# Window rows of the local attention: copied by ScalarE out of PSUM in place of DMAs between SBUF tiles

## The chip, the cores and the metric

The kernel runs on one core of a Trainium2 chip. The core has five engines with a queue of instructions each: PE (TensorE, matrix products), ACT (ScalarE), DVE (VectorE), POOL (GpSimd) and SP (SyncE, which here only starts DMAs). Engines wait for each other by semaphores. Matrix products write into PSUM, eight banks of 128 partitions x 512 floats; ACT and DVE read them there and write SBUF. The metric is device time in microseconds (us), lower is better.

## The reference

A sequence of 16 x 512 tokens of width 128 passes through four blocks, each with a residual and a layer norm. What counts here is the last one: a local attention of two layers with 8 heads of 64, in windows of 64 tokens, where each window attends to itself and to the window before it.

```python
for l in range(2):                       # x: 16 sequences x 512 tokens x 128
    h = shift_token(x)                   # upper 64 features come from the token before
    q, k, v = split(h @ wqkv[l], 3)      # 8 heads of 64 each
    q = l2norm(q) * q_scale[l];  k = l2norm(k) * k_scale[l]
    q, k = rotary_xpos(q, k)
    # window w of 64 tokens sees the keys and values of windows w-1 and w
    sim = 8 * q_w @ concat(k_{w-1}, k_w).T      # masked: later tokens, more than 64 back
    o = softmax(sim) @ concat(v_{w-1}, v_w)
    x = x + o @ wo[l]
    h = layernorm(shift_token(x)) * ln_g[l] + ln_b[l]
    a, g = split(h @ w1[l] + b1[l], 2)
    x = x + (a * gelu(g)) @ w2[l] + b2[l]
```

## The kernel before

The program is a row of phases; the one at issue is `l1_local`. For each of the two layers it runs a stage A (attention, `step_a`) and a stage B (feed-forward, `step_b`). Between stages and phases all engines meet.

**Stage A.** Work is cut into chunks of 128 tokens, that is, two windows. A sequence has four chunks, c = 0 to 3; 16 sequences make 64 chunks a layer, 128 in all. The order on each engine is written out by hand in `step_a`: step `at` works on chunk `at` and on the three (DVE: four) chunks before it, under the flags `now`, `one`, `two`, `three`. So in one step PE makes query, key and value products of chunk `at`, transposes queries and keys and makes half of the scores of chunk `at`-1, the rest of the scores and the first half of the value products of `at`-2, and the second half and the output projection of `at`-3. The loop `chunk_loop` has the four steps c = 0 to 3 in its body, so one pass is a group of four chunks.

**Banks.** Two of the eight are for products of queries and keys, two for scores, one for the weighted values (O). `MIX` is used three times a step: for the transposed queries (PE L835, copied by ACT at L951), for the transposed keys (L850, ACT L963) and for the value projection (L867, ACT L972). Each user waits until the one before has been copied. Bank 7 (`R0 + 1`) takes the transposed probabilities, first half of the heads (L846, copied at L960), then the second half (L876, copied at L945 of the next step).

**ACT in a step**, in this order: L945 second half of the probabilities of `at`-3; L938 four exponentials (`exps(0)`, each with a sum); L951 transposed queries; L955 and L957 squares of queries and keys; L960 first half of the probabilities; L963 transposed keys; L966 transposed output; L938 four exponentials (`exps(1)`); L972 the value copy into `vt`.

**DVE in a step**: L1045 sum of the rotated parts, L1050 residual, L1053 reciprocal, L1035 mask and maximum of the second half of the scores, in steps of c = 3 also the shifted tokens of the next sequence (L1014, L1015), then L1066 division of the output, L1026 and L1027 twice (rotation), L1076 sums of squares, L1035 for the first half of the scores.

**The windows.** The value product of a window pairs it with the window before it. The tokens of a chunk lie on 128 partitions; `vt[:, c]` holds their values, window 2c on partitions 0 to 63, window 2c+1 on 64 to 127, so `vt[:, c]` is the pair that window 2c+1 needs. The pair for window 2c is in a second tile, shifted by one window: partitions 0 to 63 of `vw[:, c]` hold window 2c-1 and 64 to 127 hold window 2c (`vw[0:64, 0]` is zero, for the first window). PE's product L820 takes `vw` for the first window of a chunk and `vt` for the second. Because this moves data between partitions, SP does it by DMA from `vt` (`move_windows`, L767 and L769), 64 partitions x 512 floats each: two a chunk, one where c = 3. SP waits for the value copy (`v_ev`, L764) and for the last reader of the tile (`pv_mm`, L766); PE waits for the DMA (`vw_in`, L859) ahead of the first half of the value products, two steps later.

Of the kernel before, what the change touches and what calls it, by code (L numbers as in the profile page):

```python
# [17 lines left out]
P = 128  # L18
B, T, D = 16, 512, 128
C = T // P  # L20
# [4 lines left out]
START = 4  # L25
# [11 lines left out]
def apart(eng, g):  # L37

    eng.sem_inc(g.passed, 1)
# [480 lines left out]
L_DEPTH, L_HEADS, L_DH, L_WIN = 2, 8, 64, 64  # L520
# [5 lines left out]
CHUNKS = B * C  # L526
# [7 lines left out]
def chunk_of(i, c, lag):  # L534

    d = c - lag
    return i + d // C, d % C
# [47 lines left out]
def l1_local(nc, ctx, g, w):  # L585
# [4 lines left out]
    def sem(name):  # L590
        return phase_semaphore(nc, g, "l1_" + name)

    xw, ident, bank = g.xw, g.ident, g.bank
# [24 lines left out]
    vt = sb("vt", [P, C, L_INNER])  # L618
    vw = sb("vw", [P, C, L_INNER])
# [40 lines left out]
    v_mm = sem("v_mm")  # L660
    sqq_done = sem("sqq_done")
    sqk_done = sem("sqk_done")
    rq_done = sem("rq_done")
    rk_done = sem("rk_done")
    vw_in = [sem("vw_in%d" % c) for c in range(C)]
    ss_done = sem("ss_done")
    sm_done = sem("sm_done")
    cl_done = sem("cl_done")
# [4 lines left out]
    tq_ev = sem("tq_ev")  # L673
    tk_mm = sem("tk_mm")
    tk_ev = sem("tk_ev")
    v_ev = sem("v_ev")
# [39 lines left out]
    def did(j):  # L716

        return j + (START + 1)

    def window_there(l, i, c):  # L720

        return (l * B + i + 1) * (32 if c else 16)

    def half_did(j, half):

# [6 lines left out]
    @block.sync  # L732
    def _(sp):
        sp.dma_start(tab0[:, :, :, :], w["tab"]).then_inc(cst_in, 16)
        sp.dma_start(band[:, :, :], w["band"]).then_inc(cst_in, 16)
        sp.wait_ge(rows_z, 1)
        for l in range(L_DEPTH):
            r = l * NR
            for k in range(HT):
                sp.dma_start(rows[r + k:r + k + 1, 0:widths(k)], w["b1"][l:l + 1, k * P:k * P + widths(k)]).then_inc(rows_in, 16)  # L740
                sp.dma_start(rows[r + 3 + k:r + 4 + k, 0:widths(k)],
                             w["b1"][l:l + 1, L_HID + k * P:L_HID + k * P + widths(k)]).then_inc(rows_in, 16)
            for k, name in enumerate(["b2", "ln_g", "ln_b"]):
                sp.dma_start(rows[r + 6 + k:r + 7 + k, :], w[name][l:l + 1, :]).then_inc(rows_in, 16)

        def load(l):
            sp.dma_start(w_qkv[:, :, :], w["wqkv"][bass.ds(l, 1), :, :].rearrange("l p (t n) -> p (l t) n", t=3)).then_inc(wa_in, 16)
            sp.dma_start(w_o[:, :, :], w["wo"][bass.ds(l, 1), :, :].rearrange("l (k p) n -> p (l k) n", p=P)).then_inc(wa_in, 16)
            sp.dma_start(qks[:, 0, :], w["q_scale"][bass.ds(l, 1), :].partition_broadcast(P)).then_inc(sc_in, 16)
            sp.dma_start(qks[:, 1, :], w["k_scale"][bass.ds(l, 1), :].partition_broadcast(P)).then_inc(sc_in, 16)  # L750

        def load_ff(l):
            sp.dma_start(w_1[:, :], w["w1"][bass.ds(l, 1), :, :].rearrange("l p n -> (l p) n")).then_inc(wb_in, 16)
            sp.dma_start(w_2[:, 0:2, :], w["w2"][bass.ds(l, 1), 0:2 * P, :].rearrange("l (k p) n -> p (l k) n", p=P)).then_inc(wb_in, 16)
            sp.dma_start(w_2[0:widths(2), 2, :], w["w2"][bass.ds(l, 1), 2 * P:L_HID, :].rearrange("l p n -> (l p) n")).then_inc(wb_in, 16)
        load(0)
        load_ff(0)

        def move_windows(l):
            base = l * CHUNKS  # L760
            with sp.Fori(0, B) as i:
                for c in range(C):
                    at = base + (i * C + c)
                    sp.wait_ge(v_ev, did(at))  # L764
                    apart(sp, g)
                    sp.wait_ge(pv_mm, did(at - 3))  # L766
                    sp.dma_start(vw[L_WIN:P, c, :], vt[0:L_WIN, c, :]).then_inc(vw_in[c], 16)  # L767
                    if c < C - 1:
                        sp.dma_start(vw[0:L_WIN, c + 1, :], vt[L_WIN:P, c, :]).then_inc(vw_in[c + 1], 16)  # L769
        move_windows(0)  # L770
        sp.wait_ge(res_done, CHUNKS + START)
        load(1)
        sp.wait_ge(f2_mm, B + 1)
        load_ff(1)
        move_windows(1)

    @block.tensor
    def _(pe):
# [10 lines left out]
        with pe.Fori(0, L_DEPTH) as l:  # L789
# [3 lines left out]
            def step_a(i, c):  # L793
# [3 lines left out]
                def transposes(bk, src, blocks):  # L797
                    for j, b in blocks:
                        mm = pe.transpose(bank[:, bk, j * P:(j + 1) * P], src(b), ident[:, :])
                    return mm  # L800
# [14 lines left out]
                def values(half, cc):  # L815
                    apart(pe, g)
                    for k in range(4):
                        h = slice((4 * half + k) * L_DH, (4 * half + k + 1) * L_DH)
                        for v, values_of in enumerate([vw, vt]):
                            mm = pe.matmul(bank[v * L_WIN:(v + 1) * L_WIN, O, h], pt[:, half, k, v * L_WIN:(v + 1) * L_WIN], values_of[:, cc, h],  # L820
                                           start=True, stop=True)
                    return mm
# [9 lines left out]
                if one:  # L832
                    pe.wait_ge(sm_done, did(at - 1))
                    pe.wait_ge(v_ev, did(at - 1))
                    transposes(MIX, lambda b: ra[:, 0, b * P:(b + 1) * P], [(b, b) for b in range(4)]).then_inc(tq_mm, 1)  # L835
                if three:
                    pe.wait_ge(pt_ev, half_did(at - 3, 1))
# [17 lines left out]
                if two:  # L855
                    pe.wait_ge(pt_ev, half_did(at - 2, 0))
                    pe.wait_ge(on_done, did(at - 3))
                    i2, c2 = chunk_of(i, c, 2)
                    pe.wait_ge(vw_in[c2], window_there(l, i2, c2))  # L859
                    values(0, c2)  # L860
                if one:
                    pe.wait_ge(tk_ev, did(at - 1))
                    pe.wait_ge(mhi_done, did(at - 2))
# [54 lines left out]

    @block.scalar
    def _(act):  # L920
        for x in (sqq_done, sqk_done, tq_ev, tk_ev, v_ev, elo_done, ehi_done, ot_ev, hn_done):
            act.sem_inc(x, START)
        act.sem_inc(pt_ev, 2 * START)
        act.sem_inc(gl_done, HT * START)
# [1 line left out]
        with act.Fori(0, L_DEPTH) as l:  # L926
# [4 lines left out]
            def step_a(i, c):  # L931
                at = base + (i * C + c)
                now, one, two, three = (chunk_range(i, c, k) for k in range(4))

                def exps(half):
                    cc = (c - 2) % C
                    for h in range(4 * half, 4 * half + 4):
                        a = act.activation(pb[:, c % 2, h, :], sm[:, h, :], ACT.Exp, bias=nmx[:, h:h + 1], scale=rs[:, cc, h:h + 1],  # L938
                                           accum_out=psum[:, c % 2, h:h + 1])
                    return a  # L940

                c1 = (c - 1) % C
                if three:
                    act.wait_ge(pt_mm, half_did(at - 3, 1))
                    act.copy(pt[:, 1, :, :], bank[:, R0 + 1, :].rearrange("p (h q) -> p h q", h=4)).then_inc(pt_ev, 1)  # L945
                if two:
                    act.wait_ge(nlo_done, did(at - 2))
                    exps(0).then_inc(elo_done, 1)
                if one:
                    act.wait_ge(tq_mm, did(at - 1))  # L950
                    act.copy(qT[:, :, :], bank[:, MIX, :].rearrange("p (a b) -> p a b", a=4)).then_inc(tq_ev, 1)  # L951
                if now:
                    act.wait_ge(q_mm, did(at))
                    act.wait_ge(ss_done, did(at - 1))
                    act.activation(sq[:, 0, :], bank[:, Q, :], ACT.Square).then_inc(sqq_done, 1)  # L955
                    act.wait_ge(k_mm, did(at))
                    act.activation(sq[:, 1, :], bank[:, K, :], ACT.Square).then_inc(sqk_done, 1)  # L957
                if two:
                    act.wait_ge(pt_mm, half_did(at - 2, 0))
                    act.copy(pt[:, 0, :, :], bank[:, R0 + 1, :].rearrange("p (h q) -> p h q", h=4)).then_inc(pt_ev, 1)  # L960
                if one:
                    act.wait_ge(tk_mm, did(at - 1))
                    act.copy(kT[:, :, L_WIN + c1 * P:L_WIN + (c1 + 1) * P], bank[:, MIX, :].rearrange("p (a b) -> p a b", a=4)).then_inc(tk_ev, 1)  # L963
                if three:
                    act.wait_ge(ot_mm, did(at - 3))
                    act.copy(oT[:, :, :], bank[:, R0, :].rearrange("p (a b) -> p a b", a=4)).then_inc(ot_ev, 1)  # L966
                if two:
                    act.wait_ge(n_done, did(at - 2))
                    exps(1).then_inc(ehi_done, 1)
                if now:  # L970
                    act.wait_ge(v_mm, did(at))
                    act.copy(vt[:, c, :], bank[:, MIX, :]).then_inc(v_ev, 1)  # L972

            chunk_loop(act, step_a, 3)
# [1328 lines left out]
```

## Time and profile before

| | before |
|---|---|
| time, median of three runs | 3857.49 us (3854.15 to 3861.77) |
| profiled execution, its own time | 3857.49 us |
| its span, first to last instruction | 3855.7 us |
| mean granted TensorE clock | 0.965 of full speed |
| busy: PE, DVE, ACT, POOL | 3526.2, 3220.6, 2885.9, 1838.3 us |
| first and last value copy L972 | 2376.9 and 3639.2 us, 128 of them |

The profile is of one execution. Its span is 1.8 us shorter than the time of that execution, which is the median. The page gives busy times of engines over the whole span; stage A of the two layers is read from stretches of it, here from 2400 to 2900 us, inside stage A of the first layer, and from one group of four chunks in it, from 2609 to 2644 us. Lines of the program are written L972; a tile's name in a row is cut of its number and prefix, so `l_vt` is `vt` and `l_pt` the copied probabilities; PEld are weight loads of PE.

### The profile page before, as it was taken

To read this page: it belongs to the slowest core of one execution; us is meant where nothing else is said; L and a number is where in the kernel's file an instruction comes from. 1 tells how busy PE (TensorE), PEld (TensorE's weight loads), DVE (VectorE), ACT (ScalarE), POOL (GpSimd) and SP (SyncE) were. 2 spreads that over 40 slices of the span, in tenths; PEclk is the share of its full clock that TensorE was granted. 3 is DMA by queue.
4 is the path that set the end of the run, shared out by engine and by line. 5 is a ranking of instruction groups with operands and counts; after the bars stand their busy time and mean duration, and the time that the engine had idled before them with its cause. 6 is when DMAs were issued, how large, how long until landed. Compare 5 with 4: busy or idle time off the path is not lost. (4 is left out here: it accounts for less than half of the span.)

```text
span 3855.7 us, 94996 instructions
## 1 busy us (share of the span) xinstructions
PE 3526.2 (91%) x25840; PEld 2446.5 (63%) x25841; DVE 3220.6 (84%) x10948; ACT 2885.9 (75%) x6075; POOL 1838.3 (48%) x2060
## 2 busy tenths in 40 slices
PE   7999859679999999999999985999998989999897
PEld 5777648545555555555555554777776567777755
DVE  6888556669898989898989976999996789999876
ACT  2333435589999999999999975999995479999834
POOL 2232347635444545454545545666662156566412
PEclk9999879889999999999999998999998989999998
DMA  1000111200000000000000001111110011111001
GB/s 33 10 11 10 48 65 50 77 12 2 7 2 7 3 6 3 6 3 6 3 6 3 3 1 35 28 27 28 26 26 22 0 31 26 26 27 29 21 0 44
DMA packets 75968, 74.49 MB, mean 19 GB/s; under 512 B 10973, under 2 KB 55074, under 8 KB 75682
## 3 DMA queue, kind: packets, MB, share of 16 engines
q1 hardware_dynamic: 71202, 63.43, 6.2%
q0 software_dynamic: 4608, 9.45, 0.9%
q14 instruction: 120, 0.98, 0.1%
q8 instruction: 38, 0.62, 0.1%
HBM read 30.38 MB, written 13.11 MB: 11 GB/s over the span
## 5 line engine op out<-in xcount | busy, mean ns | idle before, releaser
L270 PE MATMUL bank<-a_hid,a_w_f 128*128 128x512 f32 x1024 | 523.9, 594 | 0.0
L938 ACT ACTIVATE l_pb<-l_sm,l_nmx,l_rs 128x128 f32<-128x128 f32 x1024 | 494.3, 494 | 0.1
L380 ACT ACTIVATE a_hid<-bank,a_cols 128x512 f32<-128x512 f32 x512 | 347.2, 687 | 74.8 <-PE bank L46 73.8
L44 PE MATMUL bank<-a_x_lo,a_w_f_hi 128*128 128x512 f32 x512 | 343.1, 670 | 19.9 <-DVE a_x_lo L424 15.8
L416 DVE TENSOR_SCALAR a_xn<-bank,a_mv,a_rstd 128x128 f32<-128x128 f32 x1024 | 347.9, 403 | 15.2 <-POOL a_rstd L500 5.9
L500 POOL TENSOR_TENSOR a_rstd<-a_ve,a_mhalf 128x4 f32<-128x4 f32 x256 | 321.7, 1257 | 21.4
L498 POOL TENSOR_SCALAR a_ve<-a_mv 128x4 f32<-128x4 f32 x256 | 71.5, 279 | 447.2 <-DVE a_mv L75 447.2
L1035 DVE CUSTOM_DVE_ANT_0 l_sm<-bank,l_band 128x128 f32<-128x128 f32 x1024 | 233.9, 286 | 35.4 <-PE bank L810 33.7
L515 POOL TENSOR_TENSOR a_y<-a_att,xw_all 128x512 f32<-128x512 f32 x128 | 165.9, 1296 | 177.5 <-ACT a_att L398 177.5
L511 POOL TENSOR_TENSOR a_y<-a_ffo,xw_all 128x512 f32<-128x512 f32 x128 | 186.5, 1457 | 132.8 <-ACT a_ffo L386 132.7
L70 DVE BATCH_NORM_STATS2 a_st<-bank 128x6 f32<-128x128 f32 x1024 | 227.2, 284 | 21.6 <-PE bank L255 14.6
L270 PEld LDWEIGHTS bank<-a_hid,a_w_f 128*128 128x128 f32 x1024 | 174.9, 191 | 74.5 <-issue 62.4
L1186 POOL TENSOR_TENSOR l_rs<-l_ss,l_mhalf 128x8 f32<-128x8 f32 x128 | 212.7, 1662 | 10.6
L1176 POOL TENSOR_TENSOR l_rs<-l_ss,l_mhalf 128x8 f32<-128x8 f32 x128 | 210.5, 1645 | 0.0
L44 PE MATMUL bank<-l_w_qkv_lo,l_hs_hi 128*128 128x512 f32 x384 | 191.7, 499 | 20.5 <-POOL l_hs_lo L1164 20.5
L46 PE MATMUL bank<-a_x_hi,a_w_f_hi 128*128 128x512 f32 x512 | 203.1, 397 | 0.0
L938 ACT ACTIVATION_READ_ACCUMULATOR l_pb<-l_sm,l_nmx,l_rs 128x1 f32 x1024 | 202.4, 198 | 0.0
L45 PE MATMUL bank<-a_x_hi,a_w_f_lo 128*128 128x512 f32 x512 | 202.1, 395 | 0.0
L1184 POOL TENSOR_SCALAR l_ss<-l_ss 128x16 f32<-128x16 f32 x128 | 33.5, 262 | 345.5 <-DVE l_ss L1076 345.5
L44 PEld LDWEIGHTS bank<-a_x_lo,a_w_f_hi 128*128 128x128 f32 x512 | 97.0, 189 | 146.9 <-issue 140.9
L1026 DVE TENSOR_TENSOR l_ra<-bank,l_tab 128x512 f32<-128x512 f32 x256 | 175.1, 684 | 17.8 <-ACT l_sq L955 12.8
L347 ACT ACT_TABLE_LOAD x130 | 166.8, 1283 | 22.4 <-issue 12.1
(301 smaller groups left out, 11244.4 us busy)
## 6 DMA issues: line engine op xcount, KB each, us to landing
l_vw<-l_vt SPq DMA_DIRECT2D x224, 128.0 KB, 2.3
l_xt<-in_L_attn_hidden_states SPq DMA_DIRECT2D x64, 64.0 KB, 1.8
x_tok<-xw_all SPq DMA_DIRECT2D x16, 256.0 KB, 2.3
gn_y<-y_tok SPq DMA_DIRECT2D x16, 256.0 KB, 2.8
a_w_f<-in_L_attn_Wf SPq DMA_DIRECT2D x16, 256.0 KB, 2.7
out_x<-n_xn SPq DMA_DIRECT2D x16, 256.0 KB, 2.3
ex_w<-in_L_ffn_W SPq DMA_DIRECT2D x8, 256.0 KB, 4.3
l_w_qkv<-in_L_ffn_wqkv SPq DMA_DIRECT2D x2, 768.0 KB, 4.3
```

The costliest lines, as they stand in the source:

```text
L44: pe.matmul(out, lhs[0], rhs[1], start=True, stop=False)
L45: pe.matmul(out, lhs[1], rhs[0], start=False, stop=False)
L46: return pe.matmul(out, lhs[0], rhs[0], start=False, stop=True)
L70: last = dve.bn_stats(stats[:, c, :], x[:, c, :])
L270: return pe.matmul(bank[:, F, :], w_f2[:, f, :], hid[:, f, :], start=(f == 0), stop=(f == FT - 1))
L380: act.activation(hid[:, f, :], bank[:, H + f % 2, :], ACT.Gelu_apprx_tanh, bias=col_f1(b, f)).then_inc(h_done, 1)
L416: last = dve.tensor_scalar(dst[:, c, :], tiles(src)[:, c, :], mv[:, i, c, 0:1], rstd[:, i, c:c + 1], ALU.subtract, ALU.mult)
L500: pool.tensor_tensor(rstd[:, i, :], ve[:, i, :], mhalf[:, :], ALU.pow).then_inc(rs_s, 1)
L938: a = act.activation(pb[:, c % 2, h, :], sm[:, h, :], ACT.Exp, bias=nmx[:, h:h + 1], scale=rs[:, cc, h:h + 1], accum_out=psum[:, c % 2, h: ...
L1035: x = dve.tensor_tensor_reduce(sm[:, h, :], bank[:, S0 + r, k * P:(k + 1) * P], allowed, 1.0, MASKED * 2, ALU.add, ALU.max, mx[:, h:h + 1])
L1176: pool.tensor_tensor(rs[:, c1, 0:L_HEADS], ss[:, 0:L_HEADS], mhalf[:, 0:L_HEADS], ALU.pow).then_inc(rs_done, 1)
L1186: pool.tensor_tensor(rs[:, c, L_HEADS:], ss[:, L_HEADS:], mhalf[:, 0:L_HEADS], ALU.pow).then_inc(rsk_done, 1)
```

## The change

SP no longer moves the windows. ACT copies the value product twice more out of the bank `MIX`, each time onto the other 64 partitions: the lower window of a chunk ahead of the value copy at the end of a step, the upper window (where c < 3) at the start of the next step, ahead of L945. The counter `vw_done` takes the place of `vw_in`, and PE waits for it ahead of the transposes of the rotated queries into `MIX` (L835), not ahead of the value products any more.

```diff
--- before.py
+++ after.py
@@ -662,7 +662,7 @@
     sqk_done = sem("sqk_done")
     rq_done = sem("rq_done")
     rk_done = sem("rk_done")
-    vw_in = [sem("vw_in%d" % c) for c in range(C)]
+    vw_done = sem("vw_done")
     ss_done = sem("ss_done")
     sm_done = sem("sm_done")
     cl_done = sem("cl_done")
@@ -717,9 +717,9 @@
 
         return j + (START + 1)
 
-    def window_there(l, i, c):
-
-        return (l * B + i + 1) * (32 if c else 16)
+    def windows_moved(l, i, c):
+
+        return (l * B + i) * (C - 1) + (min(c + 1, C - 1) + START)
 
     def half_did(j, half):
 
@@ -755,24 +755,10 @@
             sp.dma_start(w_2[0:widths(2), 2, :], w["w2"][bass.ds(l, 1), 2 * P:L_HID, :].rearrange("l p n -> (l p) n")).then_inc(wb_in, 16)
         load(0)
         load_ff(0)
-
-        def move_windows(l):
-            base = l * CHUNKS
-            with sp.Fori(0, B) as i:
-                for c in range(C):
-                    at = base + (i * C + c)
-                    sp.wait_ge(v_ev, did(at))
-                    apart(sp, g)
-                    sp.wait_ge(pv_mm, did(at - 3))
-                    sp.dma_start(vw[L_WIN:P, c, :], vt[0:L_WIN, c, :]).then_inc(vw_in[c], 16)
-                    if c < C - 1:
-                        sp.dma_start(vw[0:L_WIN, c + 1, :], vt[L_WIN:P, c, :]).then_inc(vw_in[c + 1], 16)
-        move_windows(0)
         sp.wait_ge(res_done, CHUNKS + START)
         load(1)
         sp.wait_ge(f2_mm, B + 1)
         load_ff(1)
-        move_windows(1)
 
     @block.tensor
     def _(pe):
@@ -832,6 +818,7 @@
                 if one:
                     pe.wait_ge(sm_done, did(at - 1))
                     pe.wait_ge(v_ev, did(at - 1))
+                    pe.wait_ge(vw_done, windows_moved(l, *chunk_of(i, c, 1)))
                     transposes(MIX, lambda b: ra[:, 0, b * P:(b + 1) * P], [(b, b) for b in range(4)]).then_inc(tq_mm, 1)
                 if three:
                     pe.wait_ge(pt_ev, half_did(at - 3, 1))
@@ -855,9 +842,7 @@
                 if two:
                     pe.wait_ge(pt_ev, half_did(at - 2, 0))
                     pe.wait_ge(on_done, did(at - 3))
-                    i2, c2 = chunk_of(i, c, 2)
-                    pe.wait_ge(vw_in[c2], window_there(l, i2, c2))
-                    values(0, c2)
+                    values(0, (c - 2) % C)
                 if one:
                     pe.wait_ge(tk_ev, did(at - 1))
                     pe.wait_ge(mhi_done, did(at - 2))
@@ -918,7 +903,7 @@
 
     @block.scalar
     def _(act):
-        for x in (sqq_done, sqk_done, tq_ev, tk_ev, v_ev, elo_done, ehi_done, ot_ev, hn_done):
+        for x in (sqq_done, sqk_done, tq_ev, tk_ev, v_ev, vw_done, elo_done, ehi_done, ot_ev, hn_done):
             act.sem_inc(x, START)
         act.sem_inc(pt_ev, 2 * START)
         act.sem_inc(gl_done, HT * START)
@@ -939,7 +924,11 @@
                                            accum_out=psum[:, c % 2, h:h + 1])
                     return a
 
-                c1 = (c - 1) % C
+                if one:
+                    c1 = (c - 1) % C
+                    act.wait_ge(v_mm, did(at - 1))
+                    if c1 < C - 1:
+                        act.copy(vw[0:L_WIN, c1 + 1, :], bank[L_WIN:P, MIX, :]).then_inc(vw_done, 1)
                 if three:
                     act.wait_ge(pt_mm, half_did(at - 3, 1))
                     act.copy(pt[:, 1, :, :], bank[:, R0 + 1, :].rearrange("p (h q) -> p h q", h=4)).then_inc(pt_ev, 1)
@@ -969,6 +958,7 @@
                     exps(1).then_inc(ehi_done, 1)
                 if now:
                     act.wait_ge(v_mm, did(at))
+                    act.copy(vw[L_WIN:P, c, :], bank[0:L_WIN, MIX, :])
                     act.copy(vt[:, c, :], bank[:, MIX, :]).then_inc(v_ev, 1)
 
             chunk_loop(act, step_a, 3)
```

ACT's queue around the end of a step, in the body of the loop of stage A: `l_pb` are the exponentials, `l_vt` the values, `l_pt` the second half of the transposed probabilities. Before:

```order
L963 COPY l_kT<-bank 128x4x128
L965 REGISTER_ALU
L966 COPY l_oT<-bank 128x512
L938 ACTIVATE l_pb,l_psum<-l_sm,l_nmx,l_rs 128x128 x4
L972 COPY l_vt<-bank 128x512
L944 ISA
L945 COPY l_pt<-bank 128x512
L947 REGISTER_ALU
L938 ACTIVATE l_pb,l_psum<-l_sm,l_nmx,l_rs 128x128 x4
```

The same place after the change, where the step that begins is one of c = 1, 2 or 3; L923, L952, L955 and L934 are the old L938, L963, L966 and L945:

```order
L952 COPY l_kT<-bank 128x4x128
L954 REGISTER_ALU
L955 COPY l_oT<-bank 128x512
L923 ACTIVATE l_pb,l_psum<-l_sm,l_nmx,l_rs 128x128 x4
L961 COPY l_vw<-bank 64x512
L962 COPY l_vt<-bank 128x512
L929 ISA
L931 COPY l_vw<-bank 64x512
L933 ISA
L934 COPY l_pt<-bank 128x512
L936 REGISTER_ALU
L923 ACTIVATE l_pb,l_psum<-l_sm,l_nmx,l_rs 128x128 x4
```

Two copies of 64x512 have come in, one on each side of the value copy, and one instruction that waits (L929). A step of c = 0 has the first of them only.

SP's queue in the same loop before, one pass of it, of which nothing is left after the change:

```order
L767 DMA l_vw<-l_vt 64x512
L769 DMA l_vw<-l_vt 64x512
L764 REGISTER_ALU
L766 REGISTER_ALU
L767 DMA l_vw<-l_vt 64x512
L769 DMA l_vw<-l_vt 64x512
L764 REGISTER_ALU
L766 REGISTER_ALU
L767 DMA l_vw<-l_vt 64x512
L769 DMA l_vw<-l_vt 64x512
L764 REGISTER_ALU
L767 DMA l_vw<-l_vt 64x512
```

What SP still does in this phase is to load weights; those of the second layer wait for the end of the first layer's chunks, as before.

## Rows read from the trace of the kernel before

**Rows 1.** Busy us of PE, PEld, DVE, ACT, POOL; clock, DMA share, GB/s.
```profile
2400.00:2900.00 500.00, 485.03 (x5898) 387.40 (x5897) 471.50 (x1599) 461.18 (x1400) 305.70 (x351) 1.00 0.12 27
```

**Rows 2.** Waits, 2400 to 2900 us: total us, times, longest.
```profile
ACT l_pt L945 <- PE bank L799: 26.5, 58, 0.6
...
DVE l_sm L1035 <- PE bank L810: 10.8, 29, 0.6
```

**Rows 3.** ACT in time, one group: start, duration, instruction [idle before, releaser].
```profile
2609.07 0.57 ACT L972 COPY l_vt<-bank 128x512 f32<-128x512 f32 x1
2610.12 0.59 ACT L945 COPY l_pt<-bank 128x512 f32<-128x512 f32 x1 [0.48 <-PE bank L799]
...
2614.31 0.60 ACT L957 ACTIVATE l_sq<-bank 128x512 f32<-128x512 f32 x1 [0.43 <-PE bank L46]
2614.80 0.58 ACT L960 COPY l_pt<-bank 128x512 f32<-128x512 f32 x1
...
2618.15 0.58 ACT L972 COPY l_vt<-bank 128x512 f32<-128x512 f32 x1
2619.24 0.59 ACT L945 COPY l_pt<-bank 128x512 f32<-128x512 f32 x1 [0.52 <-PE bank L799]
...
2623.15 0.58 ACT L960 COPY l_pt<-bank 128x512 f32<-128x512 f32 x1
...
2626.49 0.59 ACT L972 COPY l_vt<-bank 128x512 f32<-128x512 f32 x1
2627.43 0.59 ACT L945 COPY l_pt<-bank 128x512 f32<-128x512 f32 x1 [0.35 <-PE bank L799]
...
2631.38 0.58 ACT L960 COPY l_pt<-bank 128x512 f32<-128x512 f32 x1
...
2634.72 0.58 ACT L972 COPY l_vt<-bank 128x512 f32<-128x512 f32 x1
2635.77 0.59 ACT L945 COPY l_pt<-bank 128x512 f32<-128x512 f32 x1 [0.47 <-PE bank L799]
...
2641.02 0.59 ACT L966 COPY l_oT<-bank 128x512 f32<-128x512 f32 x1 [0.28 <-PE bank L799]
...
2643.42 0.57 ACT L972 COPY l_vt<-bank 128x512 f32<-128x512 f32 x1
```

**Rows 4.** DVE in time, the same group.
```profile
2620.80 0.29 DVE L1035 CUSTOM_DVE_ANT_0 l_sm<-bank,l_band 128x128 f32<-128x128 f32 x1 [0.52 <-PE bank L810]
...
2628.98 0.29 DVE L1035 CUSTOM_DVE_ANT_0 l_sm<-bank,l_band 128x128 f32<-128x128 f32 x1
...
2637.32 0.29 DVE L1035 CUSTOM_DVE_ANT_0 l_sm<-bank,l_band 128x128 f32<-128x128 f32 x1 [0.19 <-PE bank L810]
...
2638.61 0.42 DVE L1014 COPY l_y<-xw_all 64x512 f32 x1 [0.17 <-issue]
```

**Rows 5.** DMA issues: KB each, median us to landing.
```profile
l_vw<-l_vt SPq DMA_DIRECT2D x224, 128.0 KB, 2.3
```

**Rows 6.** PE and its weight loads in time, the same group.
```profile
2615.66 0.13 PEld L820 LDWEIGHTS bank<-l_vw,l_pt 128*64 128x64 f32 x1 [0.32 <-issue]
...
2620.45 0.66 PE L799 MATMUL bank<-ident_sb,l_ra 128*128 128x128 f32 x4
...
2623.86 0.13 PEld L820 LDWEIGHTS bank<-l_vw,l_pt 128*64 128x64 f32 x1 [0.17 <-issue]
...
2632.18 0.13 PEld L820 LDWEIGHTS bank<-l_vw,l_pt 128*64 128x64 f32 x1 [0.26 <-issue]
```

**Rows 7.** Instructions by line and form, ACT, whole span: busy us, mean ns.
```profile
L985 ACT ACTIVATE l_gl<-bank,l_cols 128x512 f32<-128x512 f32 x64 | 44.2, 690 | 102.2 <-PE bank L46 100.6 <-DVE l_hm L1133 1.6
...
L992 ACT ACTIVATE l_hn_hi<-bank,l_cols 128x512 fp32r<-128x512 f32 x32 | 24.9, 778 | 50.7 <-PE bank L903 50.7
...
L985 ACT ACTIVATE l_gl<-bank,l_cols 85x512 f32<-85x512 f32 x32 | 21.9, 684 | 22.6 <-PE bank L46 22.6
...
L1466 ACT COPY l_xs<-bank 128x128 f32<-128x128 f32 x64 | 17.0, 266 | 136.2 <-PE bank L1393 136.2
```

## The prediction

> **What bounds the kernel now.** I read the busy time of one stretch first, then the waits there, then three engines in order of time. The change touches only the attention stage of the last layer pair, whose 128 chunks (64 in each of two layers) run as 32 groups of four, one group to a sequence. Inside the first of its two stretches no engine is idle for long [rows 1]: of 500 us PE is busy 485, DVE 471.5, ACT 461.2. The reader is to see that ACT, which gets all the new work, has only 39 us of room in 500, or 7.8%.
>
> Here the Trainium skill ("Trainium Kernel Development and Optimization", Performance Expectations) calls matmul busy time a bad metric and weight-load busy time a good one. The trace agrees: weight loads are busy 387 us of 500 [rows 1], so PE's 485 does not make it the bound.
>
> The waits say where the room lies [rows 2]. 26.5 us of ACT's 39 stand before one instruction, the copy L945 of the second half of the transposed probabilities, 58 times, once a chunk; the releaser is PE. DVE waits for PE's scores, 10.8 us in half of the chunks. So ACT, PE and DVE pass the lead to each other.
>
> The order in time shows how [rows 3]. A chunk on ACT goes from L945 to the value copy L972; I call the start of L972 t0. From L945 to L972 it takes 2619.24 to 2626.49 = 7.25 us in c=1, 7.29 in c=2, 7.65 in c=3 and 8.03 in c=0. From t0 to the next L945 it takes 1.09, 0.94, 1.05 and 1.05. A group is 2609.07 to 2643.42 = 34.35 us. In c=1 and c=2 ACT has no wait but the one before L945. In c=3 it waits 0.28 before L966, in c=0 0.43 before L957 and some 0.35 more in small pieces (8.03 against 7.25): that is DVE, which prepares the next sequence's shifted tokens in c=3 (2638.61 in this group [rows 4]; by this the value copies at 2609.07 and 2643.42 are those of c=3) and is late from there on.
>
> The wait before L945 is a round trip. PE transposes the exponentials that ACT finishes just before t0, and ACT copies the result about 1.05 us after t0. Of that ACT uses one copy; the rest, 0.35 to 0.52 us, is idle. This is the cover that the new copies get.
>
> **The change, part by part.**
>
> Removed: 224 DMAs on SP, 128 KB and 2.3 us to landing each [rows 5]. The value copy of a c=3 chunk starts at 2609.07 and its windows are first read by PE at 2623.86, two chunks on [rows 3, 6]: 14.8 us for a transfer of 2.3. Nothing waits for these DMAs, so I take the gain as 0. It is bounded by rival C below. SP's later weight loads wait for the end of the layer's chunks as before.
>
> Added: 128 copies of 64x512 at t0, ahead of the value copy, and 96 of 64x512 behind it, before L945: two in three steps of a group, one in the fourth (the step of c=0, which follows a c=3 chunk, has no upper half). No 64-partition instruction of ACT is in the trace. The nearest rows: a 128x512 Gelu takes 690 ns and an 85x512 one 684 [rows 7], so a third fewer partitions save nothing; the value copy itself, 128x512 from the same bank, takes 0.58 us [rows 3]. From below a 128x128 copy takes 266 ns, if rows counted like columns; from above the dearest 128x512 ACT pass takes 778 [rows 7]. I take the 128x512 copy, since the columns are the same. What counts in a queue of copies is the distance between starts: L957 at 2614.31, L960 at 2614.80, 0.49 us [rows 3]. The same 0.1 of overlap makes some 0.17 of the cheap end and 0.68 of the dear end (estimates).
>
> The Trainium skill ("ScalarE: Activation LUTs", What ACT_TABLE_LOAD costs) prices an ACTIVATE with immediate operands by its free size alone, 186 ns + 0.833 ns per element, less 93 ns of overlap back to back. That is 0.52 us for these copies, by which the sum below would be 35 us in place of 29.
>
> From t0 to L945 the time on ACT becomes three starts, 1.47 us, in c=1, c=2 and c=3. Without the upper copy it is 0.98, and PE's 1.05 still decides, so c=0 starts unchanged. Against today that is +0.38 in c=1 (1.09), +0.53 in c=2 (0.94), +0.42 in c=3 (1.05).
>
> Does this pass on? Behind L945 on ACT stand the exponentials, two squares and L960, the copy of the first half. PE's next product of probabilities and values needs L960, and it starts as that copy ends: copy end 2623.73, weight load 2623.86 in c=1; 2631.96 and 2632.18 in c=2 [rows 3, 6]. So PE has no slack there. Behind that product on PE stand the scores, the value projection, the output projection and the next chunk's scores, for which DVE waits 0.52 us in c=1 and 0.19 in c=3; in c=2 it starts them at 2628.98, with no wait shown [rows 4]. So the delays of c=1 and c=2, 0.91 us together, reach DVE's chain at the start of c=3. There DVE is the late one. ACT's own further 0.42 falls into the 0.28 that it waits before L966, and the 0.14 left falls into its waits in c=0. So a group grows by 0.38 + 0.53 = 0.91 us, to 35.26.
>
> Moved: PE's wait for the windows goes from the product to the transposes of the rotated queries, which reuse the bank. They start at 2620.45, 2.30 after t0 [rows 6]. The upper copy would end about 3 x 0.49 + 0.1 = 1.57 after t0, so 0.7 us is left and the new wait costs 0. Queued behind it on PE would be the whole chunk; that price is in rival B. The register and wait instructions that come with the copies I take at 0, since an added wait stands before L960 today and the start distance is 0.49 all the same.
>
> Sum: 32 groups x 0.91 = 29 us. The profiled execution took 3857.5 us with a span of 3855.7; it is the median of the three runs, so the forecast is 3886.6, taken as 3886 us, 0.75% slower.
>
> **The rivals.**
>
> A. The delay stays on ACT: DVE and PE keep their time, and the group is bounded by ACT's own queue. That is 4 x 7.25 + 3 x 1.47 + 1.05 = 34.46 us against 34.35, +3.5 us in all, 3861. For it: DVE waits for PE in half of the chunks only, so it has room in others [rows 2]. Against it: the product that starts as L960 ends. It decides if PE can run the product of c=1 and c=2 at its present time, that is, if L960 is not what it waits for. Parts of the 0.91 could get lost the same way.
>
> B. The copies cost more, at worst like the dearest pass: 0.68 between starts. Then c=1 and c=2 grow by 0.95 + 1.10 = 2.05. In c=3 ACT would need 7.65 - 0.28 + 2.04 = 9.41 from one t0 to the next, 0.71 over today's 8.70, which c=0's waits may take. This gives 66 to 88 us, 3923 to 3946. From 0.68 on the bank hand-over (3 x 0.68 + 0.1 + some 0.16 for the signal = 2.30) becomes a wait of PE as well. For it: writes that cross partitions on ACT stand in no row. Against it: both half-height bounds are about columns, and they lie below.
>
> C. Faster: the stall before PE's product is partly the wait for the windows that goes. It is 0.32 in c=0 and 0.26 in c=2 against 0.17 in c=1 [rows 6], so 0.15 + 0.09 = 0.24 us a group, 7.7 in all, 3850, if the added copies also stay in cover (at 0.17 between starts they would: 0.17 + 0.49 + 0.17 = 0.83 < 0.94). It decides from a landing later than some 14 us. Against it: 2.3 us [rows 5].
>
> **How the numbers follow.** The forecast has 0.62: it rests on copies like any other and on a hand-over that the rows show without slack. A has 0.15, B 0.16, C 0.07. The forecast's own range is 0.5 to 1.25 us a group, 3873 to 3897. The range takes in A (3861) and the cheaper part of B: 3860 to 3918, which leaves out C and B's dear half. About 0.2% (7.7 us) is what a measurement here can tell from no change. Faster is C, 0.07. Same is most of A, 0.11. Slower is the rest, 0.82.
>
> **What would show it.** Right: a group of about 35.3 us in the order of time; ACT busy about 97% in the same stretch; the wait before the second-half copy gone in three of four chunks; copies of 64x512 near 0.58 us, 0.49 apart; PE idle longer before its product of values, DVE before its scores; the transposes of the rotated queries not released by ACT. A shows as a group near 34.4 with DVE's waits unchanged. B shows as longer copies or PE waiting for ACT at those transposes. It is wrong if PE's product starts on time although ACT's copy is late, or if the group does not grow.

## The result, and the profile after

The change made the kernel 1.5% slower, which is twice what was forecast.

| | before | after |
|---|---|---|
| time, median | 3859.63 us (4 runs) | 3918.76 us (4 runs, 3917.24 to 3920.04) |
| ratio to before, 95% interval | | 1.0153 [1.0141, 1.0167] |
| span of the profiled execution | 3855.7 us | 3916.2 us |
| busy: PE, DVE, ACT, POOL | 3526.2, 3220.6, 2885.9, 1838.3 | 3563.2, 3222.2, 3013.2, 1838.5 us |

That is 59 us more, or 1.85 us for each of the 32 groups of four chunks; the forecast was 29 us and 0.91. The time lies 0.8 us above the range's 3918.

Line numbers have moved: the value copy L972 is L962 after, the copy of the second half of the probabilities L945 is L934, the first half L960 is L949, the key squares L957 are L946, the query squares L955 are L944, PE's product of values L820 is L806, the transposes helper L799 is L785, the scores L810 are L796, the exponentials L938 are L923. On DVE the rotation L1026 is L1016, mask and maximum L1035 are L1025. The lower window is copied at L961, the upper at L931.

Busy time in the same 500 us, columns as in [rows 1]:

```profile
2400.00:2900.00 500.00, 473.02 (x5589) 363.64 (x5580) 447.64 (x1525) 491.69 (x1425) 291.43 (x333) 1.00 0.00 0
```

ACT went from 461 to 492 us of 500, with 8 us of room left; PE and DVE fell, by 12 and 24 us. The waits of that stretch (total us, times, longest), which answer to [rows 2]:

```profile
DVE l_ra L1016 <- ACT l_sq L944: 29.0, 27, 1.1
...
PEld bank L785 <- ACT l_pb L923: 20.3, 40, 0.6
...
PE bank L806 <- ACT l_pt L949: 15.5, 41, 0.4
PEld bank L785 <- ACT l_vw L931: 12.9, 42, 0.8
...
DVE l_sm L1025 <- PE bank L796: 4.7, 13, 0.4
ACT l_sq L946 <- PE bank L46: 4.2, 13, 0.3
```

Before, ACT waited 26.5 us for PE ahead of L945. That row is gone. PE and DVE now wait for ACT, in four places, and ACT for hardly anything: 4.2 us, once a group. DVE's longest wait is now for ACT's query squares, 29.0 us, twice a group; its wait for PE's scores fell from 10.8 to 4.7 us. One group on ACT in time, which answers to [rows 3]:

```profile
2623.94 0.51 ACT L923 ACTIVATE l_pb<-l_sm,l_nmx,l_rs 128x128 f32<-128x128 f32 x1
...
2624.56 0.58 ACT L961 COPY l_vw<-bank 64x512 f32<-64x512 f32 x1
2625.15 0.59 ACT L962 COPY l_vt<-bank 128x512 f32<-128x512 f32 x1
2625.63 0.59 ACT L934 COPY l_pt<-bank 128x512 f32<-128x512 f32 x1
...
2629.44 0.60 ACT L946 ACTIVATE l_sq<-bank 128x512 f32<-128x512 f32 x1 [0.34 <-PE bank L46]
...
2633.41 0.58 ACT L961 COPY l_vw<-bank 64x512 f32<-64x512 f32 x1
2634.00 0.59 ACT L962 COPY l_vt<-bank 128x512 f32<-128x512 f32 x1
2634.61 0.58 ACT L931 COPY l_vw<-bank 64x512 f32<-64x512 f32 x1
2635.22 0.59 ACT L934 COPY l_pt<-bank 128x512 f32<-128x512 f32 x1
...
2642.54 0.58 ACT L961 COPY l_vw<-bank 64x512 f32<-64x512 f32 x1
...
2651.68 0.58 ACT L961 COPY l_vw<-bank 64x512 f32<-64x512 f32 x1
...
2660.81 0.58 ACT L961 COPY l_vw<-bank 64x512 f32<-64x512 f32 x1
```

The reader is to see two things. A copy of 64x512 takes 0.58 us, as expected, but its neighbours do not start 0.49 apart: from the lower copy to the value copy it is 0.59, to the upper copy 0.61, to L934 another 0.61. Only where no added copy is at either end (2625.15 to 2625.63) is it 0.48. And the group, from one c=3 chunk to the next, is 2624.56 to 2660.81 = 36.25 us. By steps, from one t0 (now the start of the lower copy) to the next:

| step | before | after | difference |
|---|---|---|---|
| c=0 | 9.08 | 8.85 | -0.23 |
| c=1 | 8.34 | 9.13 | +0.79 |
| c=2 | 8.23 | 9.14 | +0.91 |
| c=3 | 8.70 | 9.13 | +0.43 |
| group | 34.35 | 36.25 | +1.90 |

32 times 1.90 is 60.8 us; the spans differ by 60.5. In c=1, c=2 and c=3 ACT has no wait left, so its own queue sets these three steps.

### The profile page after: what moved, and what is told of

Its sections match the earlier page's. It is cut to its first block and busy times, and to the rows that moved or that the text cites. A ratio compares the mean times of both kernels' runs of the same rounds, so it can differ in the third digit from the quotient of the medians.

```text
span 3916.2 us, 94480 instructions
## 1 busy us (share of the span) xinstructions
PE 3563.2 (91%) x25840; PEld 2440.1 (62%) x25841; DVE 3222.2 (82%) x10948; ACT 3013.2 (77%) x6299; POOL 1838.5 (47%) x2060
## 5 line engine op out<-in xcount | busy, mean ns | idle before, releaser
L923 ACT ACTIVATE l_pb<-l_sm,l_nmx,l_rs 128x128 f32<-128x128 f32 x1024 | 495.9, 499 | 0.0
L1025 DVE CUSTOM_DVE_ANT_0 l_sm<-bank,l_band 128x128 f32<-128x128 f32 x1024 | 234.0, 286 | 22.0 <-PE bank L796 21.2
L1016 DVE TENSOR_TENSOR l_ra<-bank,l_tab 128x512 f32<-128x512 f32 x256 | 175.5, 686 | 84.2 <-ACT l_sq L944 81.2
L923 ACT ACTIVATION_READ_ACCUMULATOR l_pb<-l_sm,l_nmx,l_rs 128x1 f32 x1024 | 207.6, 203 | 0.0
L806 PE MATMUL bank<-l_vw,l_pt 128*64 128x64 f32 x2048 | 170.4, 226 | 38.9 <-ACT l_pt L949 37.1
L806 PEld LDWEIGHTS bank<-l_vw,l_pt 128*64 128x64 f32 x2048 | 138.4, 137 | 85.9 <-issue 85.9
```

The lines of the kernel that those rows point to most:

```text
L1025: x = dve.tensor_tensor_reduce(sm[:, h, :], bank[:, S0 + r, k * P:(k + 1) * P], allowed, 1.0, MASKED * 2, ALU.add, ALU.max, mx[:, h:h + 1])
```

## The experiments

Three theories stood after the result. Theory 1: ACT's queue is the bound of the whole group after the change, and the forecast was short because the copies lie further apart than 0.49 us. Theory 2: the same, but their place (all read one bank) keeps them apart. Theory 3: PE's new wait for the upper copy (12.9 us in 500) sets the time. Each time stands beside runs of the kernel before on the same chip.

**Copies of 128 rows.**

```diff
-act.copy(vw[0:L_WIN, c1 + 1, :], bank[L_WIN:P, MIX, :]).then_inc(vw_done, 1)
+act.copy(vw[:, c1 + 1, :], bank[:, MIX, :]).then_inc(vw_done, 1)
...
-act.copy(vw[L_WIN:P, c, :], bank[0:L_WIN, MIX, :])
+act.copy(vw[:, c, :], bank[:, MIX, :])
```

> The changed kernel with both added copies on all 128 partitions in place of 64 (128x512, from the whole bank, not moved between partitions), so the window tile holds the wrong windows; the count, place and columns of the copies are as in the changed kernel. Theory 1: after the change ACT's queue alone sets the group of four chunks (36.25 us in the trace after), and the size was missed because a copy of 64 partitions starts its neighbours 0.60 us apart where the forecast took 0.49. Then starts come back to 0.49, the three steps with two copies lose 0.34 us each and the fourth 0.1, 1.1 us a group, 35 us in all: about 3884 us. Theory 2: the place of the copies (all reading the bank that the value copy reads) keeps them 0.60 apart: 3919 us. Theory 3: PE's wait for the upper copy at the transposes of the rotated queries sets the time, and shorter queues on ACT bring that forward too: between the two, with PE still waiting for the upper copy and ACT with new idle time.

Measured: 3882.36 us against 3858.23, ratio 1.0064 [1.0048, 1.0081], as theory 1 expected. ACT in time:

```profile
2621.65 0.49 ACT L923 ACTIVATE l_pb<-l_sm,l_nmx,l_rs 128x128 f32<-128x128 f32 x1
...
2622.13 0.58 ACT L961 COPY l_vw<-bank 128x512 f32<-128x512 f32 x1
2622.59 0.61 ACT L962 COPY l_vt<-bank 128x512 f32<-128x512 f32 x1
2623.07 0.62 ACT L931 COPY l_vw<-bank 128x512 f32<-128x512 f32 x1
2623.55 0.62 ACT L934 COPY l_pt<-bank 128x512 f32<-128x512 f32 x1
...
2630.72 0.63 ACT L961 COPY l_vw<-bank 128x512 f32<-128x512 f32 x1
```

Twice the data, and the starts are 0.46 to 0.48 apart. Same place, same bank: theory 2 is out. This kernel has what the forecast had in its sum, copies as close as any other, and it costs 24 us over the kernel before (19 to 31 by the interval) where the forecast said 29. The other 35 of the 59 us are what the wider distance costs.

**Copies that stay on their partitions.**

```diff
-act.copy(vw[0:L_WIN, c1 + 1, :], bank[L_WIN:P, MIX, :]).then_inc(vw_done, 1)
+act.copy(vw[L_WIN:P, c1 + 1, :], bank[L_WIN:P, MIX, :]).then_inc(vw_done, 1)
...
-act.copy(vw[L_WIN:P, c, :], bank[0:L_WIN, MIX, :])
+act.copy(vw[0:L_WIN, c, :], bank[0:L_WIN, MIX, :])
```

A third edit sets the whole window tile to zero once, at the start.

> The changed kernel with both added copies of 64x512 kept on the partitions that they read (no move between partitions), so the window tile holds the wrong windows; the window tile is set to zero once at the start (some 2 us). If moving the data to other partitions is what costs the overlap of the copies, starts are 0.49 apart and the time is near 3884 us. If the number of partitions (64 against the neighbours' 128) is what costs it, starts stay 0.60 apart and the time near 3919 us. Theory 3 (PE's wait for the upper copy) says nothing on the distance and expects 3919 us.

Measured: 3894.36 us, ratio 1.0099 [1.0082, 1.0116]: between the two. ACT in time:

```profile
2608.08 0.59 ACT L961 COPY l_vw<-bank 64x512 f32<-64x512 f32 x1
2608.55 0.60 ACT L962 COPY l_vt<-bank 128x512 f32<-128x512 f32 x1
2609.18 0.58 ACT L931 COPY l_vw<-bank 64x512 f32<-64x512 f32 x1
2609.78 0.58 ACT L934 COPY l_pt<-bank 128x512 f32<-128x512 f32 x1
```

Neither expectation was right, and the rows say why. The lower copy, on partitions 0 to 63 throughout, is 0.47 from the value copy: 64 partitions alone lose nothing. The upper copy, on 64 to 127 throughout, is 0.63 and 0.60 from its neighbours: it loses without any move. What the lossy copies have in common is a first partition of 64, on the reading or the writing side, beside a neighbour that starts at 0.

**Pairs of half copies**, which go between the same partitions one behind the other.

```diff
-act.copy(vw[L_WIN:P, c, :], bank[0:L_WIN, MIX, :])
+act.copy(vw[L_WIN:P, c, 0:L_INNER // 2], bank[0:L_WIN, MIX, 0:L_INNER // 2])
+act.copy(vw[L_WIN:P, c, L_INNER // 2:], bank[0:L_WIN, MIX, L_INNER // 2:])
```

The upper copy likewise.

> The changed kernel with each added copy of 64x512 made as two of 64x256, one behind the other, so two copies in a row go between the same partitions. What the first runs left open is why a copy that reads or writes from partition 64 on starts 0.59 to 0.62 us from its neighbours, where copies from partition 0 on start 0.47 apart. If the first partition has to change between two instructions for that loss, the two halves of a pair start about 0.47 - 0.21 = 0.26 us apart (0.21 is 256 columns less, by 128x128 at 266 ns and 128x512 at 580) and only the pair's ends lose 0.12 to 0.14. If such a copy overlaps with nothing at all, the halves of a pair start 0.38 or more apart. The time goes up either way, by 7 x 0.26 = 1.8 us a group or by 7 x 0.38 = 2.7 less 7 x 0.21 = 1.5 saved in the copies: 3930 to 3960 us.

Measured: 3927.0 us against 3859.23. That is 3 us under the range expected, but from one run only, so the distances count here and not the time. ACT in time:

```profile
2608.09 0.36 ACT L962 COPY l_vw<-bank 64x256 f32<-64x256 f32 x1
2608.35 0.37 ACT L963 COPY l_vw<-bank 64x256 f32<-64x256 f32 x1
2608.73 0.59 ACT L964 COPY l_vt<-bank 128x512 f32<-128x512 f32 x1
2609.34 0.37 ACT L931 COPY l_vw<-bank 64x256 f32<-64x256 f32 x1
2609.61 0.37 ACT L932 COPY l_vw<-bank 64x256 f32<-64x256 f32 x1
2610.01 0.59 ACT L935 COPY l_pt<-bank 128x512 f32<-128x512 f32 x1
```

Inside a pair the starts are 0.26 and 0.27 apart, the expected 0.26; from the pair to its neighbour 0.38 and 0.40. So a copy from or to partition 64 overlaps with another of its kind. The loss of 0.11 to 0.14 us falls where the first partition changes.

**Lower copy behind the value copy.** Then the two copies with a 64 in them are neighbours, and three places change in place of four.

```diff
-act.copy(vw[L_WIN:P, c, :], bank[0:L_WIN, MIX, :])
-act.copy(vt[:, c, :], bank[:, MIX, :]).then_inc(v_ev, 1)
+act.copy(vt[:, c, :], bank[:, MIX, :])
+act.copy(vw[L_WIN:P, c, :], bank[0:L_WIN, MIX, :]).then_inc(v_ev, 1)
```

> The changed kernel with the lower copy behind the value copy in place of ahead of it, so in three of four steps the two copies that start at partition 64 (one writes there, one reads there) follow each other: three places with a loss in place of four. Theory 1 (ACT's queue sets the time, each such place costs 0.12 to 0.14 us): 3 x 0.13 = 0.4 us a group less, 12 us, 3906 us. If the time is set elsewhere: 3919 us.

Measured: 3903.71 us, ratio 1.0112 [1.0095, 1.0129]: 15 us under the changed kernel, 12 expected. ACT in time:

```profile
2611.78 0.59 ACT L961 COPY l_vt<-bank 128x512 f32<-128x512 f32 x1
2612.39 0.58 ACT L962 COPY l_vw<-bank 64x512 f32<-64x512 f32 x1
2612.99 0.58 ACT L931 COPY l_vw<-bank 64x512 f32<-64x512 f32 x1
2613.60 0.59 ACT L934 COPY l_pt<-bank 128x512 f32<-128x512 f32 x1
```

The two sit 0.60 apart here, for one writes at 64 and reads at 0, the other the reverse: the change counts once between them.

**One part of the change: the lower copy alone.** The kernel before with the lower copy on ACT:

```diff
-sp.dma_start(vw[L_WIN:P, c, :], vt[0:L_WIN, c, :]).then_inc(vw_in[c], 16)
+sp.dma_start(vspare[L_WIN:P, c, :], vt[0:L_WIN, c, :]).then_inc(vw_in[c], 16)
...
+act.copy(vw[L_WIN:P, c, :], bank[0:L_WIN, MIX, :])
 act.copy(vt[:, c, :], bank[:, MIX, :]).then_inc(v_ev, 1)
```

> The kernel before with one part of the change: ACT makes the copy of the lower window ahead of the value copy; the upper window goes by DMA as before, and the DMA of the lower window still runs, into a spare tile. Theory 1: from t0 to the copy of the second half of the probabilities ACT then needs 0.60 + 0.48 = 1.08 us, which PE's round trip of 1.05 covers but for the step of c=2 (0.94 before): at most 0.3 us a group, 3860 to 3870 us. So the upper copies, which stand in no idle time, make most of the 59 us. If it is rather the number of added copies that counts (0.49 to 0.60 us each, with the whole queue of ACT as the bound), four of seven copies cost 34 us: 3893 us.

Measured: 3864.58 us, ratio 1.0017 [1.0007, 1.0026], some 6 us. So 128 of the 224 copies cost a tenth of the whole. They fit the idle time of the round trip: from t0 to the copy of the second half it takes 1.07 us in this trace, where the kernel before took 0.94 to 1.09, and the row of ACT's wait ahead of that copy is gone. The 96 upper ones, behind them, make the rest; no run has the upper ones alone. It is not the number of copies that counts but what stands beyond the cover.

**The upper copy out of SBUF**, which frees the bank earlier.

```diff
-pe.wait_ge(vw_done, windows_moved(l, *chunk_of(i, c, 1)))      # PE, ahead of the transposes
...
+pe.wait_ge(vw_done, windows_moved(l, *chunk_of(i, c, 2)))      # PE, ahead of the products
...
-act.wait_ge(v_mm, did(at - 1))                                 # ACT
+act.wait_ge(v_ev, did(at - 1))
...
-act.copy(vw[0:L_WIN, c1 + 1, :], bank[L_WIN:P, MIX, :]).then_inc(vw_done, 1)
+act.copy(vw[0:L_WIN, c1 + 1, :], vt[L_WIN:P, c1, :]).then_inc(vw_done, 1)
```

> The changed kernel with the upper window copied out of the value tile in SBUF in place of the bank, so PE's transposes of the rotated queries no longer wait for that copy (PE waits for it at the value products, two steps later); the copies and their places on ACT stay. Theory 1 (ACT's queue is the bound): no gain, 3919 us, or some 4 us more as a copy out of SBUF is 40 ns longer (618 against 580 ns in the trace before). Theory 3 (the wait for the upper copy, 12.9 us in 500 on PE, is on the path): up to 0.31 us in three of four steps, 0.9 us a group, 29 us less: 3890 us.

Measured: 3918.8 us, ratio 1.0157 [1.014, 1.0174]; the changed kernel has 3918.76. In its waits PE's row on the upper copy is gone, and another stands in its place:

```profile
PEld bank L785 <- ACT l_pb L923: 22.2, 42, 0.6
...
PE bank L806 <- ACT l_pt L949: 17.5, 42, 0.6
PEld bank L785 <- DVE l_ra L1035: 15.4, 56, 0.7
```

Theory 3 expected 29 us less, so it is out. That the two times are equal is luck in part. In one group the step of c=0 takes 8.69 us where the changed kernel has 8.85, and ACT's wait ahead of the key squares has left the list; the other three steps take 9.17 to 9.18 where it has 9.13 or 9.14. So a small part of PE's wait may have been on the path, some 5 us in all, and the copy out of SBUF, 0.62 us long, took as much. ACT in time shows one thing more:

```profile
2615.61 0.59 ACT L962 COPY l_vt<-bank 128x512 f32<-128x512 f32 x1
2616.23 0.62 ACT L931 COPY l_vw<-l_vt 64x512 f32<-64x512 f32 x1
2616.76 0.57 ACT L934 COPY l_pt<-bank 128x512 f32<-128x512 f32 x1
2617.36 0.49 ACT L923 ACTIVATE l_pb<-l_sm,l_nmx,l_rs 128x128 f32<-128x128 f32 x1
```

The copy L934, which reads PSUM, starts 0.53 behind the copy out of SBUF: no loss. The loss comes one place later, 0.60 from L934 to the exponential, where it is 0.48 when no upper copy stands ahead. The exponential is the next to read SBUF.

**The shifted tokens on POOL**, in both kernels. DVE's two copies in the steps of c=3 go to POOL, ahead of its own use of them.

```diff
-if c == C - 1 and chunk_range(i, c, -1):          # DVE
-    dve.wait_ge(hs_done, did(at))
-    apart(dve, g)
-    shifted_tokens(i + 1)
...
+pool.wait_ge(rs_done, did(at - 1))                # POOL, where c == C - 1
+apart(pool, g)
+pool.tensor_copy(y[0:64, :], xw[0:64, i + 1, :])
+pool.tensor_copy(y[64:P, 1:T], xw[64:P, i + 1, 0:T - 1]).then_inc(ys_done, 1)
```

> The kernel before, with the shifted tokens of the next sequence (two DVE copies of 64x512 in the steps of c=3, 0.9 us a group) copied by POOL. It tests the reading of the trace before on which the forecast rests: that DVE is late in c=3 and that the waits of ACT in c=3 and c=0 (0.28 and 0.78 us) come from it. If so, DVE loses 0.9 us a group and the group falls towards ACT's own 33.2 us (4 x 7.25 + 4 x 1.05): 0.5 to 1.1 us a group, 16 to 35 us less, 3823 to 3842 us. If PE sets those steps, no change, 3858 us.

> The changed kernel with the same move of the shifted tokens from DVE to POOL. Theory 1 (after the change ACT's queue sets the whole group): only ACT's one wait, 0.34 us ahead of the key squares in c=0, can go: at most 11 us less, 3908 to 3919 us, so the distance to the kernel before with the same move grows to 70 us or more. The forecast's picture (DVE still sets c=3 and c=0 after the change) expects the same gain as in the kernel before: 3884 to 3903 us.

Measured: the kernel before with this move takes 3831.63 us, ratio 0.9932 [0.9916, 0.9949], faster than either kernel by more than the noise. In one group the step of c=3 falls from 8.70 to 8.29 us and that of c=0 from 9.08 to 8.63, while c=1 and c=2 stay, so the kernel before was indeed held up by DVE there. The changed kernel with it takes 3921.3 us, ratio 1.0161 [1.0144, 1.0178]: no gain. Busy time in the stretch, first of the kernel before with the move:

```profile
2400.00:2900.00 500.00, 495.05 (x6045) 397.79 (x6045) 472.01 (x1614) 468.94 (x1436) 332.15 (x389) 1.00 0.12 28
```

then of the changed kernel with it:

```profile
2400.00:2900.00 500.00, 473.18 (x5581) 364.17 (x5582) 436.46 (x1498) 491.62 (x1421) 308.70 (x361) 1.00 0.00 0
```

The same 0.9 us of work taken off DVE is worth 28 us where DVE is late and nothing where ACT is: there DVE just waits more (436 us busy against 448). ACT's busy time, 491.6, does not move. This is the plainest evidence that the bound changed engines.

## Why the prediction was wrong

- **Removing the DMAs gains nothing.** Nothing speaks against it, but no run took the DMAs away alone: the 128-row kernel, which has none, costs 24 us, and the forecast's 29 lies inside its interval. Rival C did not come.
- **The price of the added copies. This step failed.** The forecast took the duration of a copy by its columns, and that held: 64x512 takes 579 to 583 ns. But the sum went by the distance between starts, 0.49, read between two 128-row copies that both start at partition 0, and it was carried over to copies that start or end at 64. Measured are 0.59 to 0.61 behind the copies, and ahead of the lower one 0.62 from the last exponential (2623.94 to 2624.56), where the 128-row kernel has 0.48 (2621.65 to 2622.13). So a step with two copies loses at four places, some 0.5 us. From t0 to L934 it is 1.81 in place of 1.47, and from L934 to the next t0 7.32 in place of the 7.17 that the 128-row kernel has between 2623.55 and 2630.72. The bounds of 0.17 and 0.68 held the value; the row taken was not the nearest in what mattered. With copies as close as assumed the added work costs 24 us, with these 59.
- **The delays of c=1 and c=2 pass on.** They do, but the path named is not the one that the waits show. In the 128-row kernel, whose copies lie as close as the sum assumed, one group takes 35.08 us, 0.73 more than before: 0.25 in c=1, 0.36 in c=2, 0.14 in c=0 and nothing in c=3, where the sum had 0.38, 0.53, 0 and 0. The forecast led the delay from L949 through PE's product and scores to DVE. PE does wait for L949, 41 times in the stretch after the change. But DVE was to be idle longer before its scores, and that wait fell: 10.8 us before, 5.1 in the 128-row kernel, 4.7 after the change. DVE waits for ACT's query squares L944 instead, 16.1 us in the 128-row kernel and 29.0 after the change, twice a group. The squares stand ahead of L949 in ACT's queue; the forecast counted them as time on ACT and left out that DVE's rotation waits for them.
- **c=3 falls into waits that are there.** Right at the assumed distance: c=3 takes 8.68 us in the 128-row kernel and took 8.70 before. Wrong in the changed kernel, as a consequence of the size: at 9.13 us ACT's own step in c=3 is 0.43 longer than before, and c=0 gave back 0.23 of it. That DVE is late from c=3 on, the forecast's reason, held for the kernel before and no longer for the changed one: the same work taken off DVE gained 28 us there and nothing here. ACT's own queue accounts for the group: 4 x 7.32 from L934 to the next t0, 3 x 1.81 and 1.07 from t0 to L934 make 35.78 of the 36.25; the rest is the one wait in c=0.
- **The hand-over of the bank.** Nearly right in price, 0, wrong in the sign named for it: the transposes are released by ACT's upper copy in 42 of the 55 steps of the stretch. The SBUF version, without that wait, is no faster; by its step of c=0 the wait may cost up to 0.16 us a group, 5 us in all.
- **The rivals.** A (nothing passes on, 3.5 us) fell with the 128-row kernel, which costs 24. But the bound that A named, ACT's own queue, is what sets the changed kernel, at dearer copies than A had. B was the nearest: dearer copies, 66 to 88 us at 0.68 between starts, where 0.59 to 0.62 and 59 us came; its place, the hand-over, was not what decided. Its mechanism, a price of crossing, was partly right: not the crossing but the change of first partition costs.

The Trainium skill ("ScalarE: Activation LUTs", What ACT_TABLE_LOAD costs) has ACTIVATEs back to back overlap by some 93 ns, from which the prediction worked out an estimate of 0.52 us a copy. The trace before has 0.49 and the 128-row kernel 0.46 to 0.48 where both neighbours start at partition 0. Where the first partition changes, the measured overlap is about zero (0.58 long, 0.59 to 0.61 apart), and the measurement decides.

## What to carry to other kernels

A price between two instructions (the overlap of neighbours) has to be read from a pair like the one that will stand there, in partitions as well as in columns; the duration of one does not tell it. Before work is put into an engine's idle time, measure how long the idle piece is at that place: the first copy of a step fitted a wait of 0.35 to 0.52 us and was nearly free, the second was not. An engine's delay reaches others at every instruction that they wait for, so list all of them in the delayed queue, and not only the last. When three engines lead in turn, adding a few per cent to one can make it the sole bound, and then gains on the others are worth nothing until it is relieved; here relieving DVE alone, without the change, gave 0.7%.

## What the runs showed of the hardware

ScalarE copies back to back overlap by about 0.1 us (0.58 long, 0.46 to 0.49 apart) as long as neighbours start at the same partition; where one of them reads or writes from partition 64 on and the other does so from 0 on, the overlap is gone (0.59 to 0.63 apart). One side is enough: beside the value copy, the lower copy of the change differs only in where it writes (0.59 apart) and the upper one only in where it reads (0.61). Two copies of 64x256 between the same halves overlap again (0.36 long, 0.26 apart). The number of partitions alone did not change the distance: 0.47 for 64 and 0.46 to 0.48 for 128, both from partition 0 on. Distances are what to compare, as the recorded length of the copy L934 in the 128-row kernel goes from 0.59 to 0.72 us while the starts stay that close.

In the SBUF version the loss falls at the next instruction that reads the same memory, the exponential, and not at the copy in between. It looks as if reads of SBUF and of PSUM are kept apart in this; one kernel alone shows it. No run shows why the overlap is lost.
